# Block scores as one F32R product over 128 rows per head, with stacks of high and low parts built through DRAM

## The chip, the cores and the metric

One Trainium2 chip, all 8 cores, each with two of the 16 images. The time is device microseconds of the slowest core, from the first to the last instruction and what the launch adds around them; lower is better.

## The reference, cut to what matters

A 1x1 convolution attention, four layers of a block-sparse attention with a feed-forward after every second one, and a mixture of experts. The change touches the scores of queries against the means of blocks of four keys, from which both a softmax and the choice of one block per query are made:

```python
q = (x @ Wq).reshape(b, s, H, DH).transpose(0, 2, 1, 3)      # H = 8 heads, DH = 32
kc = kb.mean(3)                                             # means of blocks of C = 4 keys
sc = jnp.einsum('bhsd,bhnd->bhsn', q, kc) * scale
cmask = blk_end[None, :] <= t[:, None]
pc = msoftmax(sc, cmask[None, None])
oc = jnp.einsum('bhsn,bhnd->bhsd', pc, vc)
sel_scores = jnp.where(not_own[None, None], pc, -1.0)
top_idx = jax.lax.top_k(sel_scores, NSEL - 1)[1]
```

## The kernel before, in words

An image's 1024 tokens are two halves, g = 0 and 1, of 128 blocks of 4 tokens. A **segment** is one half of one image in one layer: SEGS = 16, numbered by layer, image, half. A segment has four **tiles** r = 0 to 3 (the r-th token of every block, 128 rows), and a tile two **units** a = 0, 1 of four heads each: 8 units per segment, UNITS = 128. Every engine runs one written-out loop over the units, `for s in range(UNITS + ...)`, and what it does in an iteration stands in a fixed order:

- PE (from L1378): optional projections of place 0; then the scores of unit s + 1 (`score_pair`, L1312 to L1337) around the transposes of e of unit s (L1397); projections of place 1; products with the block values (L1412); place 2; `gather` of unit s - 1 (L1339, products at L1360 and L1365); the ranking products (L1424); place 3. With g = 0 the first pair of heads stands ahead of the transposes, the second behind them; with g = 1 one pair stands behind each of two chunks.
- ACT: copies e_blk, evacuates the projections (all copies have line 1073), `exponentials(s + 1)` (L1136), pv_t, v_sel (L1197), the copies of hot.
- DVE: `candidates` (L1786), `largest(s + 1)` (L1777), add_terms (L1849), sums, selected_products (L1794) and selected_scores (L1800) of unit s - 1, reciprocals.
- POOL works by tiles: own_products (L1517), gate (L1625, which DVE's reciprocals of that tile wait for), weights, terms_of (L999, L1562, L1553), norms (L1527, L1533) and the offset after a feed-forward (L1547). For tile r = 1 of a segment it begins with own_products over four tokens (128x1024).
- SP issues the DMAs. Per segment it waits until the last of the projections qk 3 and vg 3 is evacuated, issues kv_prev (L1046; with g = 1 also one row, L1048), which shifts 127 partitions by one, and waits for it.

The scores of a head are an FP32 product over the 32 rows of the head, lhs qT, rhs k_mean, which holds the means of both halves of an image: 128 columns with g = 0, 256 with g = 1. An FP32 product is two instructions in the trace. Two heads run on different row groups into two banks; the second pair waits for the first (`first_pair`). The mask is added by two bf16 products (L1333).

The projections of the coming segment are placed by HEAD: ht (transposed rows) at unit 4 place 3 of the running segment, qt 0 and qt 1 (queries) in unit 5, kc (block means) in unit 6, the rest up to unit 2 of the coming one; TAIL places what follows a segment (wo, and fht, ff1, ff2 where layer 1 or 3 is left: a "tail" below means such a feed-forward). POOL makes the row norms of a tail after tile r = 0.

The scores of the first unit of a segment are made in the last iteration of the segment before; this is called the handover below. There are 15.

## Time and profile before

| | |
|---|---|
| Time, median of 3 runs | 1139.66 us (1135.85 to 1140.91) |
| Profiled execution, span of its slowest core | 1134.2 us (cores 1125.8 to 1134.2) |
| Median of the runs less that span | 5.5 us |
| PE busy | 1052.4 us, 93% |
| DVE, ACT, POOL busy | 872.6, 756.6, 681.0 us |
| Granted TensorE clock, mean of the cores | 0.978 to 0.983 |
| Units from first to last scores | 94.6 to about 1018 us |

The profiled execution has no time of its own besides its span; what the launch adds is taken from the other runs. Busy time is not the same as being the bound: the engines wait for each other in a ring, and the chain that ended last tells which of them held the others up at each moment.

### The profile page before, as it was taken

What the parts mean: (1) busy time and instruction counts of PE and PEld (TensorE: products, weight loads), DVE (VectorE), ACT (ScalarE), POOL (GpSimd) and SP (SyncE); (2) the same over time, 40 slices, a digit from 0 to 9 for tenths busy, and PEclk for the clock granted to TensorE, in tenths of its full rate; (3) what the DMA queues carried; (4) which work ended last, traced back from release to release, by engine and by line L of the source; (5) the groups of instructions that cost most, each with busy time, mean ns of one, the idle gap of its engine ahead of it and who ended that gap; (6) DMA issues with size and microseconds to landing.
All of it is one profiled execution on the core that took longest, in us unless ns stands there. A gap on an engine that the chain in (4) does not pass through costs nothing.

```text
span 1134.2 us, 22780 instructions; the slowest of 8 cores (1125.8 to 1134.2 us)
## 1 busy us (share of the span) xinstructions
PE 1052.4 (93%) x7524; PEld 729.8 (64%) x7524; DVE 872.6 (77%) x1801; ACT 756.6 (67%) x2365; POOL 681.0 (60%) x1072
## 2 busy tenths in 40 slices
PE   4988999999999999889998999999999998998898
PEld 2755566766676677567766676667666765665676
DVE  4363778797878887878877887888788876788786
ACT  2345687868786868667776777787768775864343
POOL 2112557586758684958676767685768677576310
PEclk9989999999999999999998999999999998998999
DMA  4000000000000000000000000000000000001000
GB/s 128 1 19 28 1 10 2 11 1 11 1 10 1 30 1 11 1 11 1 7 5 6 25 2 11 5 7 2 10 6 6 2 10 1 30 1 56 1 19 20
DMA packets 8034, 14.53 MB, mean 13 GB/s; under 512 B 1208, under 2 KB 3968, under 8 KB 7792
## 3 DMA queue, kind: packets, MB, share of 16 engines
q1 hardware_dynamic: 7920, 13.08, 3.6%
q8 instruction: 63, 1.03, 0.4%
q14 instruction: 51, 0.42, 0.1%
HBM read 6.80 MB, written 2.10 MB: 8 GB/s over the span
## 4 chain that ended last, share of the span: by engine, by line
PE 39%; DVE 30%; ACT 15%; POOL 9%; issue 7%; DMA 1%; SPq 0%; DVEq 0%; POOLq 0%; ACTq 0%
ACT e_tok L1136 7%; PE ps L1365 6%; DVE neg_max L1777 5%; PE ps L1326 4%; PE ps L1397 4%; DVE hot L1786 3%; DVE prod L1794 3%; DVE lg L1800 3%; DVE o_tok L1849 2%; POOL own_prod L1517 2%; DVE kv_part L1026 2%; ACT v_sel L1197 2%; PE ps L1412 2%; PE ps L1490 2%; DVE lg L1856 2%
## 5 line engine op out<-in xcount | busy, mean ns | idle before, releaser
L1136 ACT ACTIVATE e_tok<-ps,neg_max 128x128 f32<-128x128 f32 (+1 forms) x384 | 156.5, 423 | 102.8 <-DVE neg_max L1777 102.8
L1365 PE MATMUL ps<-kv_part,hot 128*128 128x256 f32 x1152 | 188.4, 306 | 0.0
L1365 PEld LDWEIGHTS ps<-kv_part,hot 128*128 128x128 f32 x1152 | 155.2, 190 | 18.2 <-issue 10.4
L1326 PE MATMUL ps<-k_mean,big_a 32*128 32x256 f32 (+1 forms) x1024 | 153.8, 376 | 4.0 <-ACT e_tok L1136 3.4
L1794 DVE TENSOR_TENSOR prod<-ps,qs 128x512 f32<-128x512 f32 x128 | 87.7, 685 | 81.9 <-ACT v_sel L1197 81.4
L999 POOL TENSOR_TENSOR terms<-v_sel,pt 128x512 f32<-128x512 f32 x126 | 146.9, 1226 | 4.9
L1849 DVE TENSOR_REDUCE o_tok<-terms 128x256 f32<-128x1792 f32 (+1 forms) x64 | 141.2, 2207 | 1.1 <-POOL terms L1553 1.1
L1786 DVE TENSOR_SCALAR hot<-e_blk,e_top 128x512 bf16<-128x512 f32 x192 | 100.9, 534 | 36.9 <-ACT e_blk L1073 34.4
L1073 ACT ACTIVATE e_blk<-ps 128x512 f32<-128x512 f32 x192 | 116.5, 633 | 18.2 <-PE ps L1397 17.1
L1397 PE MATMUL ps<-const,e_tok 128*128 128x128 f32 x768 | 123.9, 284 | 0.9 <-ACT hot L1073 0.3
L1326 PEld LDWEIGHTS ps<-k_mean,big_a 32*128 32x128 f32 x1024 | 77.2, 184 | 53.4 <-issue 41.0
L1073 ACT ACTIVATE hot<-ps 128x512 fp32r<-128x512 f32 x192 | 111.2, 626 | 0.0
L1517 POOL TENSOR_TENSOR own_prod<-qs,kv 128x256 f32<-128x256 f32 (+1 forms) x64 | 105.7, 1662 | 5.8 <-ACT kv L1073 5.8
L1397 PEld LDWEIGHTS ps<-const,e_tok 128*128 128x128 f32 x768 | 84.1, 141 | 37.3 <-ACT hot L1073 13.9
L1360 PE MATMUL ps<-kv,hot 128*128 128x256 f32 x384 | 102.9, 391 | 0.0
L1197 ACT ACTIVATE v_sel<-ps 128x512 f32<-128x512 f32 x128 | 79.3, 620 | 21.5 <-PE ps L1365 13.2
L1777 DVE TENSOR_REDUCE neg_max<-ps 128x4 f32<-128x512 f32 (+1 forms) x96 | 90.9, 947 | 0.8 <-PE ps L1333 0.7
L1800 DVE TENSOR_REDUCE lg<-prod 128x16 f32<-128x512 f32 x128 | 87.8, 686 | 4.4
L1562 POOL TENSOR_TENSOR terms<-kv,pt 128x256 f32<-128x256 f32 (+1 forms) x64 | 89.6, 1401 | 0.1
L1625 POOL TENSOR_TENSOR sums<-sums,gates 128x24 f32<-128x24 f32 x64 | 15.0, 235 | 112.7 <-DVE sums L1826 111.7
L1136 ACT ACTIVATE e_tok<-ps,neg_last 128x256 f32<-128x256 f32 (+1 forms) x128 | 52.1, 421 | 41.8 <-DVE neg_last L1777 41.8
L1136 ACT ACTIVATION_READ_ACCUMULATOR e_tok<-ps,neg_max 128x1 f32 x384 | 79.6, 207 | 0.0
(241 smaller groups left out, 2306.2 us busy)
## 6 DMA issues: line engine op xcount, KB each, us to landing
kv_prev<-kv SPq DMA_DIRECT2D x16, 254.0 KB
w<-nsa_w SPq DMA_DIRECT2D x1, 1050.0 KB
w<-nsa_w SPq DMA_DIRECT2D x2, 525.0 KB, 3.7
kv<-x SPq DMA_DIRECT2D x2, 512.0 KB, 7.0
x_store<-v_sel SPq DMA_DIRECT2D x2, 512.0 KB, 2.6
qs<-x_store SPq DMA_DIRECT2D x2, 512.0 KB, 3.2
own_prod<-moe_w SPq DMA_DIRECT2D x2, 512.0 KB, 4.8
out<-kv SPq DMA_DIRECT2D x4, 256.0 KB, 2.0
```

The source lines that it names most:

```text
L999: return engine.tensor_tensor(terms[:, u // CH % 2, a * P:(a + 1) * P, 0:R].rearrange("p (h d) j -> p h j d", h=HC), v_sel[:, u % VSLOTS, ...
L1073: ins = nc.scalar.activation(dst, src, func, **kw)
L1136: nc.scalar.activation(e_tok[:, s % 2, h, 0:n], score(s, h), ACT.Exp, bias=max_of(s)[:, h:h + 1], accum_out=sums[:, t, 0, a * HC + h:a * H ...
L1326: last = nc.tensor.matmul(score(u, h), qT[rows, a, t * P:(t + 1) * P], k_mean[rows, seg // G % 2, a, 0:n], start=pair == 0, stop=False)
L1365: last = nc.tensor.matmul(dst, one, kv_part[:, c, part, a * HC + h, :], start=(c == 0 and part == 0), stop=(c == g and part == PARTS - 1))
L1397: last = nc.tensor.transpose(dst[:, h * P:(h + 1) * P], e_tok[:, s % 2, h, c * P:(c + 1) * P], ident)
L1517: nc.gpsimd.tensor_tensor(own_prod[:, slot:slot + n].rearrange("p j (h d) -> p j h d", h=H), q, keys, ALU.mult).then_inc(own_mul, 1)
L1777: nc.vector.tensor_reduce(max_of(u).rearrange("p (k b) -> p k b", k=PAIRS), scores(u), AX.X, ALU.max, negate=True).then_inc(negmax_ready, 1)
L1786: nc.vector.tensor_scalar(hot0[:, c, :], chunks(e_blk, u)[:, c, :], e_top[:, 0:1], None, ALU.is_ge).then_inc(hot0_ready, 1)
L1794: nc.vector.tensor_tensor(prod[:, u % 2], gathers[:, :, :, 0, :], q.unsqueeze(2).broadcast_to([P, HC, R, DH]), ALU.mult).then_inc(kdot_rea ...
L1800: nc.vector.tensor_reduce(lg[:, t, a * HC:(a + 1) * HC, R:2 * R], prod[:, u % 2], AX.X, ALU.add).then_inc(sel_ready, 1)
L1849: nc.vector.tensor_reduce(o_tok[:, r, :], terms[:, tile % 2, :, 0:terms_count(tile)], AX.X, ALU.add).then_inc(o_ready, 1)
```

## The change

Queries and block means are split into a high part (rounded to F32R by ACT, a second copy out of the same bank) and a low part (POOL: full value minus high part). A stack of 128 rows holds for each head, in four groups of 32 rows, the query parts high, low, high, low and the mean parts high, high, low, low; one F32R product over 128 rows then gives all four part products. Since the groups are other partitions than those on which the parts are made, SP moves them through DRAM: stores of 512 KB per query part and 64 KB x 2 per key part, then four loads per tile into q_stack (two slots) and four per segment into k_stack (four slots), 128 KB each with rows of 512 bytes. The first two units keep the FP32 products. All scores of a unit now stand together, ahead of the transposes with g = 0 and behind the first chunk with g = 1. ht, qt and kc of the coming segment are placed earlier, block_mean one unit earlier. To make room, v_sel has 4 slots for 6, pv_out 2 for 4, prod one for two.

```diff
-VSLOTS = 6
-PVSLOTS = 4
+VSLOTS = 4
+PVSLOTS = 2
+QSLOTS = 2
+STACK = P // DH
...
-        k_mean = sb("k_mean", [P, 2, CH, NBLK])
+        k_mean = sb("k_mean", [P, CH, P])
+        k_high = sb("k_high", [P, CH, P], F32R)
+        k_low = sb("k_low", [P, CH, P])
+        q_low = sb("q_low", [P, CH, BANK])
+        q_stack = sb("q_stack", [P, QSLOTS, H, P], F32R)
+        k_stack = sb("k_stack", [P, 2 * G, H, P], F32R)
...
-        HEAD = (((-4, 3), "ht"), ((-3, 1), "qt 0"), ((-3, 2), "qt 1"), ((-2, 2), "kc"), ((-2, 2), "qk 0"),
+        HEAD = (((-4, 1), "ht"), ((-4, 3), "qt 0"), ((-3, 1), "qt 1"), ((-3, 2), "kc"), ((-2, 2), "qk 0"),
...
+                    def store_queries(k):
+                        sp.wait_ge(q_split, CH * (k + 1))
+                        for part, src in enumerate((q_high(k), q_low[:])):
+                            sp.dma_start(q_store[k % 2, part].rearrange("a p t -> p a t"), src).then_inc(q_stored, 16)
+                    def load_queries(tile):
+                        k, r = divmod(tile, R)
+                        if r == (k == 0):
+                            sp.wait_ge(q_stored, 32 * (k + 1))
+                        if tile >= QSLOTS:
+                            sp.wait_ge(s_ready, CH * (tile - QSLOTS + 1))
+                        for i in range(STACK):
+                            src = q_store[k % 2, i % 2].rearrange("a (h d) (r x) -> d (a h) r x", h=HC, r=R)[:, :, r, :]
+                            sp.dma_start(q_stack[i * DH:(i + 1) * DH, tile % QSLOTS].bitcast(F32), src).then_inc(q_loaded[tile % QSLOTS], 16)
+                    def move_keys(k):
+                        sp.wait_ge(k_split, k + 1)
+                        for part, src in enumerate((k_high[:].bitcast(F32), k_low[:])):
+                            sp.dma_start(k_store[k % 2, part].rearrange("a p n -> p a n"), src).then_inc(k_stored, 16)
+                        sp.wait_ge(k_stored, 32 * (k + 1))
+                        if k >= 2 * G:
+                            sp.wait_ge(s_ready, PER * (k - k % G - G))
+                        for i in range(STACK):
+                            src = k_store[k % 2, i // 2].rearrange("a (h d) n -> d (a h) n", h=HC)
+                            sp.dma_start(k_stack[i * DH:(i + 1) * DH, k_slot(k)].bitcast(F32), src).then_inc(k_loaded, 16)
                     for k in range(SEGS):
                         g = k % G
+                        store_queries(k)
+                        if k:
+                            load_queries(R * k)
+                        move_keys(k)
                         evacuated(sp, max([("qk", k, R - 1), ("vg", k, R - 1)], key=X_USE.get))
...
                         sp.wait_ge(prev_in, 16 * previous_loads(k + 1))
+                        for r in range(1, R):
+                            load_queries(R * k + r)
...
                         elif name == "qt":
-                            out(key, qT[:, n, g * BANK:(g + 1) * BANK], bank, ACT.Copy, scale=SCALE)
+                            if seg:
+                                act.wait_ge(q_stored, 32 * seg)
+                            out(key, qT[:, n, g * BANK:(g + 1) * BANK], bank, ACT.Copy, last=False, scale=SCALE)
+                            out(key, q_high(seg)[:, n].bitcast(F32R), bank, ACT.Copy, scale=SCALE)
...
+                            out(key, k_mean[:], means, ACT.Copy, last=False, scale=1.0 / R)
+                            out(key, k_high[:], means, ACT.Copy, scale=1.0 / R)
...
                             if key[1] >= PVSLOTS:
-                                act.wait_ge(o_ready, key[1] - PVSLOTS + 1)
+                                act.wait_ge(term_ready, TERMED[key[1] - PVSLOTS + 1])
...
+                    def make_scores(u):
+                        if u < FP32_UNITS:
+                            first_scores(u)
+                            return
+                        seg, g, r, a, t = unit(u)
+                        tile = u // CH
+                        pe.wait_ge(exp_ready, HC * u)
+                        if a == 0:
+                            pe.wait_ge(q_loaded[tile % QSLOTS], 16 * STACK * q_loads(tile))
+                        if r == (seg == 0) and a == 0:
+                            pe.wait_ge(k_loaded, 16 * STACK * (seg + 1))
+                        first = k_slot(seg) - g
+                        for h in range(HC):
+                            nc.tensor.matmul(score(u, h), q_stack[:, tile % QSLOTS, a * HC + h, :], k_stack[:, first:first + g + 1, a * HC + h, :],
+                                             start=h < 2, stop=False)
+                        mask_scores(u)
...
                             if ahead and g == 0:
-                                score_pair(s + 1, 0)
+                                make_scores(s + 1)
...
-                                if ahead:
-                                    score_pair(s + 1, c if g else 1)
+                                if ahead and g and c == 0:
+                                    make_scores(s + 1)
...
+                    def split_queries(seg):
+                        if seg:
+                            pool.wait_ge(q_stored, 32 * seg)
+                        for n in range(CH):
+                            evacuated(pool, ("qt", seg, n))
+                            nc.gpsimd.tensor_tensor(q_low[:, n], qT[:, n, seg % G * BANK:(seg % G + 1) * BANK], q_high(seg)[:, n],
+                                                    ALU.subtract).then_inc(q_split, 1)
...
+                        if r == 1 and ahead:
+                            split_queries(seg + 1)
                         if r < 2:
                             own_products(seg, [3 + r])
+                        if r == 1 and ahead:
+                            split_keys(seg + 1)
...
                         dve.wait_ge(v_out, u + 1)
-                        nc.vector.tensor_tensor(prod[:, u % 2], gathers[:, :, :, 0, :],
+                        if u:
+                            dve.wait_ge(sel_ready, u)
+                        nc.vector.tensor_tensor(prod[:], gathers[:, :, :, 0, :],
...
-                        if q == 5 and ahead is not None:
+                        if q == 4 and ahead is not None:
                             block_mean(ahead)
```

## Rows read from the trace of the kernel before

**Rows 1.** The page: busy time of the engines, and the chain by engine and line.
```profile
PE 1052.4 (93%) x7524; PEld 729.8 (64%) x7524; DVE 872.6 (77%) x1801; ACT 756.6 (67%) x2365; POOL 681.0 (60%) x1072
...
PE 39%; DVE 30%; ACT 15%; POOL 9%; issue 7%; DMA 1%; SPq 0%; DVEq 0%; POOLq 0%; ACTq 0%
ACT e_tok L1136 7%; PE ps L1365 6%; DVE neg_max L1777 5%; PE ps L1326 4%; PE ps L1397 4%; DVE hot L1786 3%; DVE prod L1794 3%; DVE lg L1800 3%; DVE o_tok L1849 2%; POOL own_prod L1517 2%; DVE kv_part L1026 2%; ACT v_sel L1197 2%; PE ps L1412 2%; PE ps L1490 2%; DVE lg L1856 2%
```

**Rows 2.** The page's groups: busy us, mean ns, idle before and its releaser.
```profile
L1326 PE MATMUL ps<-k_mean,big_a 32*128 32x256 f32 (+1 forms) x1024 | 153.8, 376 | 4.0 <-ACT e_tok L1136 3.4
...
L1849 DVE TENSOR_REDUCE o_tok<-terms 128x256 f32<-128x1792 f32 (+1 forms) x64 | 141.2, 2207 | 1.1 <-POOL terms L1553 1.1
```

**Rows 3.** Timeline of PE: start us, us, engine, line, operation, instructions merged.
```profile
559.80 1.11 PE L1365 MATMUL ps<-kv_part,hot 128*128 128x256 f32 x8
...
572.13 1.99 PE L1360 MATMUL ps<-kv,hot 128*128 128x256 f32 x8
...
612.73 0.70 PE L1326 MATMUL ps<-k_mean,big_a 32*128 32x256 f32 x4
613.36 0.66 PE L1397 MATMUL ps<-const,e_tok 128*128 128x128 f32 x4
```

**Rows 4.** Timeline of POOL: one operation of 128x512 with two inputs.
```profile
604.25 1.27 POOL L1547 TENSOR_TENSOR xa<-xa,f_all 128x512 f32<-128x512 f32 x1
```

**Rows 5.** Timeline at four handovers: POOL's tile r = 1, next segment's first scores.
```profile
247.62 2.38 POOL L1517 TENSOR_TENSOR own_prod<-qs,kv 128x1024 f32<-128x1024 f32 x1
...
256.21 0.70 PE L1326 MATMUL ps<-k_mean,big_a 32*128 32x256 f32 x4
...
304.27 2.37 POOL L1517 TENSOR_TENSOR own_prod<-qs,kv 128x1024 f32<-128x1024 f32 x1
...
317.07 0.49 PE L1326 MATMUL ps<-k_mean,big_a 32*128 32x128 f32 x4
...
544.54 2.36 POOL L1517 TENSOR_TENSOR own_prod<-qs,kv 128x1024 f32<-128x1024 f32 x1
...
554.01 0.49 PE L1326 MATMUL ps<-k_mean,big_a 32*128 32x128 f32 x4
...
605.48 2.35 POOL L1517 TENSOR_TENSOR own_prod<-qs,kv 128x1024 f32<-128x1024 f32 x1
```

**Rows 6.** Timeline of SP's queue: kv_prev, and what SP issued after waiting for it.
```profile
99.56 0.71 SPq L1046 DMA_DIRECT2D kv_prev<-kv  x1
...
371.26 0.58 SPq L1046 DMA_DIRECT2D kv_prev<-kv  x1
...
384.45 0.35 SPq L1039 DMA_DIRECT2D w<-nsa_w  x1
```

**Rows 7.** Timeline: kv_prev's issue and the scores of a segment's third unit.
```profile
319.94 0.60 SPq L1046 DMA_DIRECT2D kv_prev<-kv  x1
...
330.42 0.49 PE L1326 MATMUL ps<-k_mean,big_a 32*128 32x128 f32 x4
...
557.84 0.60 SPq L1046 DMA_DIRECT2D kv_prev<-kv  x1
...
570.01 0.49 PE L1326 MATMUL ps<-k_mean,big_a 32*128 32x128 f32 x4
```

**Rows 8.** DMA: the queue's share, us to landing by transfer, and the busiest window.
```profile
q1 hardware_dynamic: 7920, 13.08, 3.6%
...
x_store<-v_sel SPq DMA_DIRECT2D x2, 512.0 KB, 2.6
...
own_prod<-moe_w SPq DMA_DIRECT2D x2, 512.0 KB, 4.8
out<-kv SPq DMA_DIRECT2D x4, 256.0 KB, 2.0
...
1026.00:1028.00 2.00, 1.57 (x22) 1.06 (x22) 1.69 (x3) 1.81 (x6) 0.66 (x4) 1.00 1.01 264
```

**Rows 9.** Windows: length; PE, PEld, DVE, ACT, POOL busy; clock; DMA share; GB/s.
```profile
590.00:610.00 20.00, 18.09 (x119) 13.13 (x117) 15.08 (x30) 10.01 (x36) 18.02 (x26) 0.83 0.00 1
```

More of the change, by code:

```diff
@@ L55 @@
 BIAS_PARTS = 3
-VSLOTS = 6
-PVSLOTS = 4
+VSLOTS = 4
+PVSLOTS = 2
+QSLOTS = 2
+STACK = P // DH
+DMA_SCRATCH = 1024
 CWSLOTS = 2
@@ L229, in build, with q_high @@
         q_tok = qs
+        def q_high(seg):
+            side = (seg + 1) % G
+            return big_a[:, :, side * BANK:(side + 1) * BANK]
         gates = sb("gates", [P, T, 3, H])
@@ L244, in build @@
         own_w = sb("own_w", [P, H])
-        prod = sb("prod", [P, 2, HC, R, DH])
+        prod = sb("prod", [P, HC, R, DH])
         neg_best = sb("neg_best", [P, H])
@@ L670, in build @@
         first_pair = sem("first_pair")
+        q_split = sem("q_split")
+        k_split = sem("k_split")
+        q_stored = sem("q_stored")
+        k_stored = sem("k_stored")
+        q_loaded = [sem(f"q{n}_loaded") for n in range(QSLOTS)]
+        k_loaded = sem("k_loaded")
         gates_ready = sem("gates_ready")
@@ L889, in build, with q_loads, k_slot @@
         CHUNKS_BEFORE = [sum(unit(v)[1] + 1 for v in range(u)) for u in range(UNITS + 1)]
+        FP32_UNITS = CH
+        def q_loads(tile):
+            return (tile + QSLOTS - 1) // QSLOTS
+        def k_slot(seg):
+            return G * (seg // G % 2) + seg % G
         def max_of(u):
@@ L1337, in score_pairs, with mask_scores @@
-                    def score_pairs(u):
-                        for pair in range(PAIRS):
-                            score_pair(u, pair)
+                    def mask_scores(u):
+                        g = unit(u)[1]
+                        for b in range(2):
+                            masked = ps[:, b, :].rearrange("p (k x) -> p k x", k=PAIRS)[:, :, g * P:(g + 1) * P]
+                            last = nc.tensor.matmul(masked, identb[:], maskb[:, 0:PAIRS * P].rearrange("p (k x) -> p k x", k=PAIRS),
+                                                    start=False, stop=True)
+                        last.then_inc(s_ready, 1)
@@ new lines, in first_scores @@
+                    def first_scores(u):
+                        seg, g, r, a, t = unit(u)
+                        evacuated(pe, ("qt", seg, a))
+                        evacuated(pe, ("kc", seg, 0))
+                        if u:
+                            pe.wait_ge(exp_ready, HC * u)
+                        for pair in range(PAIRS):
+                            if pair:
+                                pe.wait_ge(first_pair, u + 1)
+                            for h in range(2 * pair, 2 * pair + 2):
+                                rows = slice(h * DH, (h + 1) * DH)
+                                last = nc.tensor.matmul(score(u, h), qT[rows, a, t * P:(t + 1) * P], k_mean[rows, a, :],
+                                                        start=pair == 0, stop=False)
+                            if pair == 0:
+                                last.then_inc(first_pair, 1)
+                        mask_scores(u)
@@ L1375, in _ @@
                         if place == 0:
-                            score_pairs(0)
+                            make_scores(0)
                     pe.wait_ge(x1_ready, G * IMAGES)
@@ L1696, in _ @@
                     pool.wait_ge(const_ready, CONST_READY)
+                    split_queries(0)
+                    split_keys(0)
                     own_products(0, range(3))
@@ L1799, in selected_scores @@
                         dve.wait_ge(kdot_ready, u + 1)
-                        nc.vector.tensor_reduce(lg[:, t, a * HC:(a + 1) * HC, R:2 * R], prod[:, u % 2], AX.X, ALU.add).then_inc(sel_ready, 1)
+                        nc.vector.tensor_reduce(lg[:, t, a * HC:(a + 1) * HC, R:2 * R], prod[:], AX.X, ALU.add).then_inc(sel_ready, 1)
                     def local(tile):
```

43 lines of the change are left out of this document (15 added, 28 removed).

## The prediction

> **What bounds the kernel now.** I read the page first: PE is busy 93% of the span, but only 39% of the chain that ended last is PE, 30% is DVE and 15% ACT [rows 1]. So the unit loop is two things by turns: stretches in which PE runs without a gap, and stretches in which the next unit waits for the round ACT exponentials, PE transposes, ACT copy, DVE maximum. The score products (L1326) are busy 153.8 us [rows 2], yet stand in the chain with 4% of the span, 45 us [rows 1]: most of them are hidden today. Then I read the timelines around the moment at which one segment hands over to the next, because there the change hangs new DMA chains on the loop: when POOL begins its tile r = 1, and when PE begins the scores of the next segment's first unit [rows 5]; and SP's own rows, to see how long its existing transfer kv_prev takes [rows 6].
>
> **The PE part.** A pair of heads over 256 columns occupies PE for 613.36 - 612.73 = 0.63 us, a unit with g = 1 has two pairs, 1.26 us. The F32R products that the gather already makes, over 128 rows and 256 columns, take 1.11/8 = 0.14 us each, so four heads cost 0.56 us: 0.70 us less per unit [rows 3]. For g = 0 the trace has no F32R product with 128 columns. Lower bound 0.14 us each (I take it that fewer columns cost no more), upper bound half of today's 256-column pair, 0.31; today's unit is about 0.84 us (two pairs at two thirds of 0.63), so the gain is between +0.28 and -0.4 us, and I take +0.2. Counted on all 64 + 64 units that is 58 us, but only what lies on the chain counts: 45 us times 0.45 is 20 us, of which I keep 17, since part of it falls into stretches that wait for DMA after the change. The two orders of work differ too: with g = 0 all scores and the mask now stand ahead of the transposes of e, some 0.35 us later for ACT, which is covered as long as DVE's products and sums of the unit before run (about 1.4 us); with that cover gone it costs 0.35 us times 64, 22 us.
>
> On a row and a rule: a single FP32 product over 128 rows and 256 columns takes 1.99/4 = 0.50 us, a pair on two row groups 0.63 [rows 3], so the row groups share about 1.6 times. The Trainium skill (TensorEngine Tiling, Overview) puts the gain of a contract dimension of at most 32 at up to 4 times, and giving the row groups up would forfeit it; by that rule a pair would be 0.50 us and the saving 0.44 us per unit instead of 0.70. The rows decide for 0.70.
>
> **ACT and POOL.** ACT gets three more copies per segment, two of 128x512 and one of 128x256; POOL three subtractions. A POOL operation of 128x512 with two inputs takes 1.27 us [rows 4], so splitting the queries costs 2.5 us and the keys about 0.7. They stand in tile r = 1, ahead of and behind own_products; gate (which DVE's reciprocals wait for) comes 2 to 3 us later than now. I cost that at nothing on the path, since it delays units 6 and 7 of a segment, and the DMA chain below ends later still; if the chain were short, this cover is gone and it costs 15 x 2 to 3 us = 30 to 45 us. The single prod buffer waits for an operation that DVE has just finished in its own order: nothing. The four v_sel and two pv_out buffers make ACT wait for POOL's terms of two tiles back in the unit in which DVE's add_terms waits for the same, and DVE's idle time there is 1.1 us in all [rows 2]: nothing.
>
> **First stall: the keys' way through DRAM.** SP does in order: store the queries' parts, wait, load the first tile's stack, store the keys' parts, wait, load the key stack. From POOL's start of r = 1 in the trace:
> - 2.5 us, both query subtractions;
> - 1 MB stored. One 512 KB transfer lands after 2.6 us, and the busiest window moves 264 GB/s, so another 512 KB is 2.0 us more; with issue 5.0 us [rows 8];
> - four loads issued at about 0.45 us (SP's rows read 0.58 to 0.71 for kv_prev [rows 6], smaller ones less): 1.9 us;
> - keys stored, 256 KB behind these loads, near the 2.0 us of a 256 KB transfer [rows 8]: 3.2 us;
> - four key loads of 128 KB, issue 1.4 and the last landing 2.5: 3.9 us.
> Together 16.5 us; bounds 13.5 (every transfer as fast as the 2.0 row) and 19.5 (each of the four legs as the 4.8 us of the two 512 KB loads in 512-byte rows [rows 8], partly overlapped). Before the change the scores of the next segment came 256.21 - 247.62 = 8.6 us after that start (g = 0), 317.07 - 304.27 = 12.8 (g = 1), and with a feed-forward tail 612.73 - 605.48 = 7.3 (g = 0) and 9.5 (g = 1) [rows 3, 5]. There are 15 handovers: 5 x 7.9 + 4 x 3.7 + 3 x 9.2 + 3 x 7.0 = 103 us.
>
> **Second stall: the queries behind kv_prev.** After the key loads SP issues kv_prev, as now, and then waits for it before load_queries of tiles 1 to 3. From issue at 371.26 until SP passed its wait at 384.45 are 13.2 us [rows 6]. Then the four query loads, 3.9 us: the scores of a segment's third unit (tile 1) can't start before 17.1 us after the issue. The issue itself follows the first unit's scores by 319.94 - 317.07 = 2.9 us (up to 4.3 with a tail). So 20.0 us between the scores of units 0 and 2 of a segment, against 330.42 - 317.07 = 13.4 now; with a tail 557.84 - 554.01 + 17.1 = 20.9 against 570.01 - 554.01 = 16.0 [rows 5, 7]. Per handover 6.6 us in the nine without a tail and 4.9 in the six with one; in the eight that lead to g = 1 today's units are longer (two chunks to transpose), which I estimate at 1.3 us, and so the loss is that much smaller: 4 x 6.6 + 5 x 5.3 + 3 x 4.9 + 3 x 3.6 = 78 us. In segment 0 kv_prev, issued at 99.56 [rows 6], is pushed behind the stores and key loads by about 9 us as well (5.0 and 3.9 from above); with the 6.6 us of a handover that is 16 us.
>
> **Clock.** In 590 to 610 us the granted clock is 0.83 of full, that is 1.2 instead of 2.4 GHz for 6.8 us, in a stretch in which PE stood still for no more than 1.9 us in all [rows 9]. With stalls of 4 to 9 us this will recur at nearly every one. Half clock costs PE at most 3.4 us each time, but in the units right behind a stall only some 0.6 us lie on the path: 30 x 0.6 = 18 us.
>
> **Sum.** 103 + 78 + 16 + 18 - 17 = +198 us on a span of 1134.2, 1332 us. The median of the three runs is 5.5 us above that span, so 1338 us. It is the forecast.
>
> **Rivals.**
> - *The transfers are hidden (the other side).* If the keys arrived within 7 to 9 us of POOL's start of r = 1, and kv_prev plus the query loads within 10 us, no stall is left, and 20 us of score work leave the chain, less a few for POOL: about 1125 us. For it: DMA engines are almost idle (3.6% [rows 8]), and the jobs of the next head are made a unit earlier. Against it: 5 + 3.2 us for two round trips alone, and 13.2 us measured for kv_prev. Faster decides from a sum of both stalls below about 1 us per segment. Chance 0.03; that gain and stall cancel within 0.5%: 0.02.
> - *Only the first stall.* If most of kv_prev's 13.2 us were a wait of its own and it landed in about 3 us, the second stall vanishes: 1134 + 103 + 8 + 9 - 17 + 5.5 = about 1243 us. For it: it moves only 254 KB, and a 256 KB transfer lands in 2.0 us [rows 8]. Against it: SP's row at 384.45. Chance 0.12. By the fit of the Trainium skill (DMA: Bandwidth & Descriptors, fixed cost 2.0 us and bytes over 436 GB/s) kv_prev would land in an estimated 2.6 us; the trace disagrees by a factor of five.
> - *The clock stays low.* If after each of 30 stalls the whole 3.4 us of lost PE time are on the path, 102 instead of 18 us: about 1422 us. For it: PE-bound units follow with g = 1; against it: the loop is not PE-bound with g = 0. Chance 0.09.
> The forecast has 0.74.
>
> **Numbers.** Inside the forecast's case the legs of the first stall are uncertain by 3 us each way (45 us in all), those of the second by 1.5 (22 us), and DVE and POOL may use the stalls to catch up by as much as 2 us per segment (30 us): 1250 to 1400. The lower end is taken down to 1235, to hold the case with one stall, the upper to 1405. A measurement of this kernel tells 0.5% from no change. Slower 0.95, same 0.02, faster 0.03.
>
> **What would show it.** Right: PE idle at the handover, released by DMA into k_stack, 4 to 9 us; again two units later, released by DMA into q_stack; kv_prev still 13 us from issue; score products near 0.14 us each; the granted clock below 1 in most windows of 20 us. Wrong: no PE wait for DMA over 1 us; then the chain would show POOL's sums or DVE, and the time would lie near 1125. The step most likely to fail is the 16.5 us of the key chain.

## The result, and the profile after

The changed kernel takes 1433.2 us (median; 1429.8 to 1444.0), the kernel before 1140.3 beside it: ratio 1.259 [1.253, 1.265], some 294 us slower, where the forecast said 198 and the range ended at 1405. The direction and the two stalls were right, the size was not. To compare runs from different moments, "+x us" below is always (ratio to the kernel before, in the same measurement, less 1) times 1136.5 us, about the usual time of the kernel before.

The page of the changed kernel: busy shares, clock by slice, the DMA queue, the chain by engine and by line, then two groups of instructions and the transfers with median us to landing.

```profile
PE 1057.7 (74%) x7020; PEld 788.3 (55%) x7020; DVE 875.0 (61%) x1801; ACT 780.9 (55%) x2413; POOL 732.7 (51%) x1120
...
PEclk9997789878978797868888698878987888789899
...
q1 hardware_dynamic: 111280, 75.49, 18.0%
...
DMA 29%; PE 24%; DVE 19%; POOL 9%; ACT 7%; SPq 6%; issue 5%; POOLq 0%; DVEq 0%; ACTq 0%
...
L1422 PE MATMUL ps<-k_stack,q_stack 128*128 128x256 f32 (+1 forms) x504 | 103.6, 335 | 210.4 <-DMA q_stack<-q_store 110.3
...
q_stack<-q_store SPq DMA_DIRECT2D x252, 128.0 KB, 2.8
q_store<-big_a SPq DMA_DIRECT2D x16, 512.0 KB, 2.8
q_store<-q_low SPq DMA_DIRECT2D x16, 512.0 KB, 3.7
k_stack<-k_store SPq DMA_DIRECT2D x64, 128.0 KB, 2.6
```

PE is busy about as long as before (1057.7 us against 1052.4 [rows 1]) in a span 296 us longer: it waits. Its busy time did not fall with the cheaper score products (103.6 us against 153.8 [rows 2]), since everything else on it runs at a lower clock, 0.850 on this core where it was 0.98. The chain is now 29% DMA and 6% SP's queue. The queue's share rose from 3.6% [rows 8] to 18%. That is a mean over the whole span; while loads run the engines are much fuller (0.74 in one window below), so it doesn't tell what a single transfer waits for. The clock digits, nearly all 9 before, are mostly 7 to 9.

Four waits that bear on the forecast (us in total, times, longest). Others grew more, such as DVE's for ACT's e_blk (34 to 270 us), but those are the same stalls seen from engines further round the ring.

```profile
PE ps L1422 <- DMA q_stack<-q_store: 110.3, 16, 17.0
PE ps L1422 <- DMA k_stack<-k_store: 98.6, 15, 11.2
ACT e_tok L1205 <- DVE neg_last L1884: 86.5, 32, 6.4
DVE inverse L1945 <- POOL sums L1726: 75.4, 28, 7.8
```

Of the kernel before, the last two.

```profile
ACT e_tok L1136 <- DVE neg_last L1777: 41.8, 20, 3.7
DVE inverse L1836 <- POOL sums L1625: 35.6, 23, 3.1
```

The first two are the stalls of the forecast. Of the last two, the later gate was named there and costed at nothing: DVE's reciprocals wait for it 40 us longer in all. What that costs is taken up below. The longer wait for DVE's last maximum wasn't named.

One handover with a feed-forward tail, the counterpart of 605.48 and 612.73 in [rows 3, 5]. POOL:

```profile
614.01 2.50 POOL L1641 TENSOR_TENSOR q_low<-big_a 128x512 f32<-128x512 f32 x2
616.47 2.36 POOL L1602 TENSOR_TENSOR own_prod<-qs,kv 128x1024 f32<-128x1024 f32 x1
618.78 0.72 POOL L1649 TENSOR_TENSOR k_low<-k_mean,k_high 128x256 f32<-128x256 f32 x1
619.46 0.23 POOL L1726 TENSOR_TENSOR sums<-sums,gates 128x24 f32<-128x24 f32 x1
```

SP's queue:

```profile
616.53 0.38 SPq L1076 DMA_DIRECT2D q_store<-big_a  x1
616.95 0.47 SPq L1076 DMA_DIRECT2D q_store<-q_low  x1
620.70 1.80 SPq L1087 DMA_DIRECT2D q_stack<-q_store  x4
622.55 0.45 SPq L1093 DMA_DIRECT2D k_store<-k_high  x1
623.04 0.47 SPq L1093 DMA_DIRECT2D k_store<-k_low  x1
627.58 1.79 SPq L1099 DMA_DIRECT2D k_stack<-k_store  x4
637.85 0.64 SPq L1109 DMA_DIRECT2D kv_prev<-kv  x1
638.53 4.13 SPq L1111 DMA_DIRECT2D kv_prev<-kv  x1
651.13 1.29 SPq L1087 DMA_DIRECT2D q_stack<-q_store  x3
```

PE, the scores of the segment's first and third unit:

```profile
633.04 1.19 PE L1422 MATMUL ps<-k_stack,q_stack 128*128 128x256 f32 x4 [8.81 <-DMA k_stack<-k_store]
...
657.08 1.19 PE L1422 MATMUL ps<-k_stack,q_stack 128*128 128x256 f32 x4 [5.43 <-DMA q_stack<-q_store]
```

The legs of the keys' way can be read off one under the other: 2.5 us of subtractions (forecast 2.5), 4.2 until the queries are stored (5.0), 1.9 for SP to issue their loads (1.9), 5.0 until the keys are stored (3.2), 5.5 until their loads have landed and PE begins (3.9): 19.0 us against 16.5. Over all handovers it is 15.8 to 19.9, mean 17.6. The second stall: kv_prev issued 4.8 us after the scores (2.9 to 4.3 in the forecast), 13.3 until SP is past it (13.2), 5.9 for the loads behind it (3.9). In both places it is the four loads and a short store behind other transfers that I had priced too low. The four products take 1.19 us here and 0.72 where the clock is full (at 644.09 in the same trace), drain included.

Windows cut where the clock changes: length; PE, PEld, DVE, ACT, POOL busy; clock; DMA share; GB/s.

```profile
584.00:609.00 25.00, 21.13 (x146) 14.89 (x138) 21.63 (x42) 16.39 (x56) 21.79 (x36) 1.00 0.08 20
609.00:624.00 15.00, 11.09 (x43) 7.53 (x43) 6.29 (x15) 6.56 (x24) 14.34 (x17) 0.50 0.29 96
624.00:633.00 9.00, 0.24 (x1) 0.00 (x0) 1.54 (x4) 1.28 (x4) 1.83 (x6) 0.50 0.39 104
633.00:636.00 3.00, 2.96 (x11) 2.51 (x12) 0.00 (x0) 0.42 (x1) 0.00 (x0) 0.50 0.00 0
636.00:653.00 17.00, 13.09 (x100) 9.76 (x98) 12.86 (x25) 12.56 (x45) 5.89 (x9) 1.00 0.11 28
653.00:657.00 4.00, 0.00 (x0) 0.00 (x0) 0.73 (x3) 0.18 (x1) 3.45 (x6) 0.52 0.74 151
657.00:663.00 6.00, 5.24 (x32) 4.12 (x33) 2.68 (x3) 2.57 (x7) 0.00 (x0) 0.50 0.14 41
```

The clock is halved (1.2 GHz for 2.4) twice. The first time it falls at about 609, within an idle time of PE of 1.9 us in the feed-forward tail. In the kernel before it falls in the same tail, for 6.8 us in the window of [rows 9]; here it stays low through the first stall and 3 us beyond it. Between the stalls it is full. It falls again in the second stall and stays low for 6 us beyond it.

### The profile page after: what moved, and what is told of

It reads as the page before. It is cut to its first block, busy times and chain, and to the rows that moved or that the text cites. A ratio compares the mean times of both kernels' runs of the same rounds, so it can differ in the third digit from the quotient of the medians.

```text
span 1430.2 us, 22503 instructions; the slowest of 8 cores (1407.7 to 1430.2 us)
## 1 busy us (share of the span) xinstructions
PE 1057.7 (74%) x7020; PEld 788.3 (55%) x7020; DVE 875.0 (61%) x1801; ACT 780.9 (55%) x2413; POOL 732.7 (51%) x1120
## 4 chain that ended last, share of the span: by engine, by line
DMA 29%; PE 24%; DVE 19%; POOL 9%; ACT 7%; SPq 6%; issue 5%; POOLq 0%; DVEq 0%; ACTq 0%
DMA kv_prev<-kv 14%; DMA q_store<-q_low 4%; DMA q_stack<-q_store 4%; PE ps L1445 4%; DMA k_store<-k_low 4%; DMA k_stack<-k_store 3%; SPq L1087 3%; PE ps L1422 3%; PE ps L1482 3%; POOL q_low L1641 3%; DVE neg_max L1884 3%; DVE kv_part L1056 2%; ACT e_blk L1138 2%; PE ps L1575 2%; PE ps L1562 2%
## 5 line engine op out<-in xcount | busy, mean ns | idle before, releaser
L1422 PE MATMUL ps<-k_stack,q_stack 128*128 128x256 f32 (+1 forms) x504 | 103.6, 335 | 210.4 <-DMA q_stack<-q_store 110.3
L1422 PEld LDWEIGHTS ps<-k_stack,q_stack 128*128 128x128 f32 x504 | 80.8, 225 | 229.8 <-issue 224.1
L1450 PE MATMUL ps<-kv_part,hot 128*128 128x256 f32 x1152 | 198.2, 317 | 0.0
L1450 PEld LDWEIGHTS ps<-kv_part,hot 128*128 128x128 f32 x1152 | 165.7, 202 | 15.5 <-issue 6.6
L1029 POOL TENSOR_TENSOR terms<-v_sel,pt 128x512 f32<-128x512 f32 x126 | 152.7, 1276 | 4.9 <-POOL pt L1760 0.2
L1482 PE MATMUL ps<-const,e_tok 128*128 128x128 f32 x768 | 133.8, 303 | 1.9 <-ACT pv_t L1138 0.9
L1445 PE MATMUL ps<-kv,hot 128*128 128x256 f32 x384 | 124.1, 454 | 1.4 <-DVE prod L1903 1.4
L1497 PE MATMUL ps<-e_blk,vc 128*32 128x128 f32 x1536 | 77.8, 311 | 51.7 <-ACT e_blk L1138 50.9
L1482 PEld LDWEIGHTS ps<-const,e_tok 128*128 128x128 f32 x768 | 104.0, 158 | 18.8 <-issue 3.8
L1497 PEld LDWEIGHTS ps<-e_blk,vc 128*32 128x32 f32 x1536 | 38.2, 118 | 102.2 <-ACT e_blk L1138 97.5
```

The source lines that it names most:

```text
L1029: return engine.tensor_tensor(terms[:, u // CH % 2, a * P:(a + 1) * P, 0:R].rearrange("p (h d) j -> p h j d", h=HC), v_sel[:, u % VSLOTS, ...
L1422: nc.tensor.matmul(score(u, h), q_stack[:, tile % QSLOTS, a * HC + h, :], k_stack[:, first:first + g + 1, a * HC + h, :], start=h < 2, sto ...
L1445: last = nc.tensor.matmul(dst, one.bitcast(F32), kv[:, c, :, :, (a * HC + h) * DH:(a * HC + h + 1) * DH].rearrange("p j k d -> p (j k) d") ...
L1450: last = nc.tensor.matmul(dst, one, kv_part[:, c, part, a * HC + h, :], start=(c == 0 and part == 0), stop=(c == g and part == PARTS - 1))
L1482: last = nc.tensor.transpose(dst[:, h * P:(h + 1) * P], e_tok[:, s % 2, h, c * P:(c + 1) * P], ident)
L1497: last = nc.tensor.matmul(dst[h * DH:(h + 1) * DH, 0:P], vc[:, lo:lo + DH], chunks(e_blk, s)[:, c, h * P:(h + 1) * P], start=(c == 0), sto ...
```

## The experiments

Theory A: two DMA waits per segment, priced as forecast or somewhat higher, and the clock behind them. Theory B, the rival that grew out of the waits above: work costed at nothing (POOL's subtractions, order, buffers) costs too.

### The second stall

**Queries of tile 1 loaded ahead of kv_prev.**

```diff
                         move_keys(k)
+                        load_queries(R * k + 1)
 ...
-                        for r in range(1, R):
+                        for r in range(2, R):
```

> The queries of tile 1 are loaded before kv_prev is issued. Theory A (two DMA chains hold PE at each handover, the second one because the load stands behind the 13 us of kv_prev): PE's waits for DMA into q_stack (110 us in the changed kernel) almost vanish, the scores of units 0 and 2 of a segment come 16 to 17 us apart again instead of 22.5, and the time falls by about 90 us to 1345. Rival B (the loads are slow because the core's DMA engines are loaded, whatever stands ahead of them): the waits move but keep most of their length, at most 20 us are gained.

Measured: 1293.5 us, 1.139 [1.136, 1.141], so 137 us less than the changed kernel. PE's waits for q_stack fell from 110.3 us to 7.4, and the scores of units 0 and 2 of a segment stand 16.3 us apart in the mean, as expected, instead of 22.5. Theory A holds, above its expected size: the 90 us were this shorter distance alone (6.2 us 15 times, 93 us), and some 39 us more came back behind unit 2, where no stall lowers the clock any longer (both from the table under "Why the prediction was wrong").

**kv_prev in two transfers, of 112 and 15 partitions.** Without touching the order.

```diff
-                        sp.dma_start(kv_prev[1:P, g], kv[0:P - 1, g, R - 1]).then_inc(prev_in, 16)
+                        sp.dma_start(kv_prev[1:PREV, g], kv[0:PREV - 1, g, R - 1]).then_inc(prev_in, 16)
+                        sp.dma_start(kv_prev[PREV:P, g], kv[PREV - 1:P - 1, g, R - 1]).then_inc(prev_in, 16)
```

> kv_prev as two DMAs of 112 and 15 partitions in place of one of 127. If the 13 us are owed to the transfer running on a single engine, it lands in about 3 us, the query loads behind it are no longer late, and the time falls by about 90 us as when they are issued ahead. If the 13 us are a delay of SBUF to SBUF copies as such, it stays at 13 us and the time within 1% of 1433.

Measured: 1295.3 us, 1.145 [1.138, 1.151]: the same gain by quite another edit. The 13 us were the shape of one transfer.

**The same cut in the kernel before.**

> The kernel before, with its transfer kv_prev cut into one of 112 partitions and one of 15. In the changed kernel this cut alone gave 138 us. My theory: before the change the same 13 us lie beside the unit loop, since POOL asks for kv_prev only at the end of the segment; so no change within 0.5% (1131 to 1141), with SP past its wait about 4 us after the issue instead of 13.2. Rival: the long transfer cost something already before (POOL's fifth own product waits for it); then 2 to 5 us per segment, 1070 to 1110 us.

Measured: 1.0015 [1.0005, 1.0025], no change. SP's queue in that run:

```profile
371.03 0.51 SPq L1047 DMA_DIRECT2D kv_prev<-kv  x1
371.58 0.83 SPq L1048 DMA_DIRECT2D kv_prev<-kv  x1
372.45 0.55 SPq L1050 DMA_DIRECT2D kv_prev<-kv  x1
374.19 0.35 SPq L1040 DMA_DIRECT2D w<-nsa_w  x1
```

SP is past its wait 3.2 us after the issue, where it took 13.2 before [rows 6]. So a transfer that was four times too slow had cost nothing, as nothing stood behind it that anyone was waiting for.

### The clock

**Idle bf16 products (24 and 20) ahead of PE's two waits**, so that it isn't idle.

```diff
+                        if seg and a == 0 and r == 1:
+                            keep_warm(ps[:, 0, :], WARM_Q)
+                        if seg and a == 0 and r == 0:
+                            keep_warm(ps[:, 0, :], WARM_K)
                         if a == 0:
                             pe.wait_ge(q_loaded[tile % QSLOTS], 16 * STACK * q_loads(tile))
```

> PE runs 20 bf16 products ahead of the wait for the key stack and 24 ahead of the wait for the query stack of tile 1 (about 4.3 and 5.2 us at full clock), into the score banks, whose contents are overwritten. Theory C (about 95 us that the forecast missed are mostly TensorE at 1.2 GHz behind each stall): the granted clock returns from 0.85 to above 0.93, units behind a stall last 2 to 3 us less, and the time falls by 40 to 60 us to about 1380. Rival: only the transfers are longer than forecast; the time stays within 10 us of 1433 or rises by what the products outlast the stalls.

Measured: 1374.4 us, 1.211 [1.208, 1.214], 54 us less than the changed kernel by the ratios, with no transfer moved; the mean clock of the cores, 0.85 to 0.87 before, was 0.94 to 0.95. The forecast had 18 us for the clock.

**The same, ahead of the key wait alone, on top of the queries loaded ahead.**

> The run with the queries of tile 1 loaded ahead of kv_prev (1293.5 us, clock 0.90), with 20 idle bf16 products ahead of PE's wait for the key stack. In the changed kernel warm products ahead of both waits gave 59 us. If half of that belongs to each wait: 1255 to 1270 us and a clock near 0.94. Rival, as with the short chain, where it was 7 us: the wait for the keys costs time and not clock, 1280 to 1293 us, and the 59 us came almost wholly from the second wait.

Measured: 1274.1 us, 1.116 [1.109, 1.123], 26 us less than without the products by the ratios, give or take 8 by the two intervals; the clock 0.925 to 0.949. That is about half of the 54, and leaves some 28 for the second wait, by difference. The median lies a little above the expected 1255 to 1270; the ratio of the usual 1136.5 gives 1268, inside it and below the rival's 1280.

### Work costed at nothing

**No transfers.** Stores, loads and the waits for them are gone, the stacks hold zeros (so the scores are masks only); ACT's copies and POOL's subtractions stay.

```diff
-                        store_queries(k)
-                        if k:
-                            load_queries(R * k)
-                        move_keys(k)
...
-                        for r in range(1, R):
-                            load_queries(R * k + r)
...
-                        if a == 0:
-                            pe.wait_ge(q_loaded[tile % QSLOTS], 16 * STACK * q_loads(tile))
-                        if r == (seg == 0) and a == 0:
-                            pe.wait_ge(k_loaded, 16 * STACK * (seg + 1))
```

> The stores to DRAM and the loads of both stacks are left out, and the waits for them; the stacks stay zero, so the scores are the mask alone. The copies of ACT and the subtractions of POOL stay. By the forecast's terms: 17 us gained by PE, 30 to 45 us lost by POOL's later gate now that its cover is gone: 1153 to 1168. Rival (the splits hide anyway): about 1123. Rival (the order of scores ahead of the transposes costs as well): above 1168.

Measured: 1177.0 us, 1.036 [1.034, 1.037]: +40 us without a single transfer, more than any expectation but the last. Whether stacks of zeros run like stacks of real values was not tested. DVE's wait for the sums stays long.

```profile
DVE inverse L1933 <- POOL sums L1714: 76.2, 28, 7.8
```

**The same without ACT's copies and POOL's subtractions**, that is the score products, their order, the buffers and the earlier jobs alone.

> The changed kernel without anything that feeds the stacks: no stores and loads, no ACT copies, no POOL subtractions; the stacks hold zeros. Left are the F32R score products, their order against the transposes of e, the smaller buffers and the earlier jobs of the next head. My forecast's step for this part is -17 us, so 1116 to 1124 us, and the granted clock near 0.97. Then the three ACT copies and three POOL subtractions per segment, which I costed at nothing, are what takes the kernel without transfers from there to 1177 us, about 55 us. Rival: it is the order of the work with g = 0 and the buffers that cost, 22 us or more, and ACT and POOL only the rest: 1140 to 1165 us.

Measured: 1136.2 us, 0.998 [0.996, 1.001]: neither theory's number. The products' 17 us aren't there, but nothing is lost either; something takes them back.

```profile
DVE inverse L1921 <- POOL sums L1708: 42.4, 23, 4.7
```

**No transfers, but POOL's subtractions behind gate, weights and terms of tile r = 1.**

```diff
-                        if r == 1 and ahead:
-                            split_queries(seg + 1)
...
                         terms_of(tile)
+                        if r == 1 and ahead:
+                            split_queries(seg + 1)
+                            split_keys(seg + 1)
```

> The changed kernel without the transfers (stacks of zeros), as the run that gave 1177 us, but with POOL's three subtractions behind gate, weights and terms of tile r = 1 instead of ahead of the gate. Nothing waits for their result here except the copies of the next segment. If they cost by making the gate late (DVE inverse waits 76 us for POOL's sums in that run, 36 before the change), this gives 25 to 40 us back: 1137 to 1152 us, with DVE's wait for the sums near 36 us. Rival: what costs is that POOL has 4 us more work per segment wherever it stands, or the ACT copies: 1165 to 1180 us.

Measured: 1160.8 us, 1.021 [1.019, 1.023]: the place was worth 16 us, less than expected, though DVE's wait fell to about its length without subtractions, as expected:

```profile
DVE inverse L1932 <- POOL sums L1714: 41.2, 22, 4.7
```

**ACT's copies without POOL's subtractions.**

> The run of the score products alone (1136.2 us) with ACT's three more copies per segment, without POOL's subtractions and without transfers. With both and POOL's work ahead of the gate it was 1177, with POOL's work behind it 1160.8. If the remaining 25 us are the copies (16 x 1.7 us of ACT time, in a loop whose round goes through ACT): 1155 to 1162 us. Rival: they are POOL's load wherever it stands: 1135 to 1142 us.

Measured: 1139.2 us beside 1139.6, 0.998 [0.995, 1.001]. The three copies cost nothing; my expectation put the remaining 25 us on them and was wrong. So all 42 us between this run and the one with everything but transfers hang on POOL's subtractions (ACT's waits for those of the segment before went with them). What of them is left at the late place has a reason that I hadn't thought of. In the run with late subtractions DVE is busy 905 us, in this one 879 and in the one with early subtractions 878. Of these 27 us 22 are two groups of instructions, hot<-e_blk (117 us against 101) and the mask on lg (22 against 15). A stretch of the run with late subtractions, POOL and then DVE:

```profile
633.06 2.51 POOL L1631 TENSOR_TENSOR q_low<-big_a 128x512 f32<-128x512 f32 x2
```

```profile
633.25 1.12 DVE L1907 TENSOR_SCALAR lg<-lg,first_mask 128x32 f32<-128x32 f32 x1
634.41 0.22 DVE L1918 TENSOR_REDUCE smax<-lg 128x8 f32<-128x64 f32 x1
634.55 1.30 DVE L1880 TENSOR_SCALAR hot<-e_blk,e_top 128x512 bf16<-128x512 f32 x1
```

The same two DVE instructions in the run without subtractions:

```profile
602.20 0.24 DVE L1902 TENSOR_SCALAR lg<-lg,first_mask 128x32 f32<-128x32 f32 x1
602.62 0.48 DVE L1875 TENSOR_SCALAR hot<-e_blk,e_top 128x512 bf16<-128x512 f32 x1
```

The small one takes 1.12 us instead of 0.24 and ends about when POOL's first subtraction does (633.06 + 1.25 = 634.31); the large one, 1.30 instead of 0.48, ends 0.3 us after the second does (633.06 + 2.51 = 635.57). So the subtractions hold DVE up at the late place and the gate at the early one. The 16 us between the places are the difference of two costs, not a part of one sum.

**Three edits to the run with the score products alone**, each undoing one companion, and a fourth run with the last two together: the buffers (six v_sel, four pv_out, two prod); the order

```diff
                             if ahead and g == 0:
-                                make_scores(s + 1)
+                                make_scores(s + 1, 0)
...
-                                if ahead and g and c == 0:
-                                    make_scores(s + 1)
+                                if ahead:
+                                    make_scores(s + 1, c if g else 1)
```

(part 0 issues heads 0 and 1, part 1 heads 2 and 3 and the mask); and the jobs of the next head

```diff
-        HEAD = (((-4, 1), "ht"), ((-4, 3), "qt 0"), ((-3, 1), "qt 1"), ((-3, 2), "kc"), ((-2, 2), "qk 0"),
+        HEAD = (((-4, 3), "ht"), ((-3, 1), "qt 0"), ((-3, 2), "qt 1"), ((-2, 2), "kc"), ((-2, 2), "qk 0"),
...
-                        if q == 4 and ahead is not None:
+                        if q == 5 and ahead is not None:
```

> The run of the score products alone (no copies, subtractions or transfers; 1136.2 us) with the buffers of the kernel before: six v_sel, four pv_out, two prod, and DVE's and ACT's old waits; k_stack holds two slots of zeros. I costed the smaller buffers at nothing: no change, 1132 to 1140 us. Rival: they eat the gain of the products: 1117 to 1126 us.

> The run of the score products alone (1136.2 us) with the score products in the order of before: for g = 0 heads 0 and 1 ahead of the transposes of e and heads 2 and 3 with the mask behind them, for g = 1 one pair behind each chunk. My theory now: the order costs what the faster products save; ACT's wait for DVE's last maximum was 41.8 us before and is 64.4 in that run. Then 1117 to 1126 us with that wait near 45. Rival: the order costs nothing, as I forecast, and the products' saving isn't on the path, so 1132 to 1140 us.

> The run of the score products alone (1136.2 us) with the jobs of the next head and DVE's block means at their old places. Theory: no difference, 1132 to 1140 us, since the jobs are the same. Rival: the earlier jobs collide with PE-bound units of the segment and cost 10 us or more: 1117 to 1127 us.

> The run of the score products alone (1136.2 us) with both the order of the score products and the jobs of the next head as before the change. Each alone gave 11 us. If they are different microseconds: 1110 to 1118 us, about 2% faster than before, and my forecast's -17 us for the products holds once its two companions are undone. Rival: both shorten the same wait, the second gives nothing more: 1121 to 1127 us.

| run | us | ratio to before |
|---|---|---|
| score products alone | 1136.2 | 0.998 [0.996, 1.001] |
| buffers back | 1135.8 | 0.999 [0.998, 1.001] |
| order back | 1124.8 | 0.990 [0.987, 0.993] |
| head's jobs back | 1126.0 | 0.991 [0.989, 0.993] |
| order and head's jobs back | 1121.3, before 1139.6 | 0.983 [0.981, 0.986] |

The buffers cost nothing. Order and earlier jobs cost 9.5 and 8.4 us, and together 17: different microseconds. The last run's median is inside the rival's 1121 to 1127, but its ratio, 0.983 of the usual 1136.5, gives 1117.5 and decides for the theory. With both undone the products gain 19 us. What I named as the sign of the order's cost, ACT's wait for DVE's last maximum, did not move (64.4 us before the edit, 65.7 after), so by which wait the order costs stays open. Undoing the jobs did shorten it, to 53.8; its gain lies between unit 2 of a segment and POOL's next tile r = 1, where the run takes 509 us in all instead of 522.

### The length of the keys' way

**kv_prev in two, queries of tile 1 ahead of it, and both stores issued before SP waits for either.**

```diff
                         store_queries(k)
+                        store_keys(k)
                         if k:
                             load_queries(R * k)
-                        move_keys(k)
+                        load_keys(k)
+                        load_queries(R * k + 1)
```

> The changed kernel with kv_prev in two transfers (112 and 15 partitions), the queries of tile 1 loaded ahead of it, and both stores issued before SP waits for either, so that the two round trips through DRAM overlap. The first two alone gave 1293 and 1295 us and overlap almost entirely, since both take away the second stall. The third should take 2 to 3 us out of the 17.6 us of the keys' way, 15 times, and some of the clock: 1235 to 1260 us if the legs of the way simply add up (my theory). Rival: the transfers share the DMA engines, so that two at once take as long as one after the other: 1280 to 1295 us.

Measured: 1250.4 us, 1.101 [1.099, 1.103], 43 us less than with the queries ahead alone, inside the expected range. A handover of that run, SP's queue and PE:

```profile
528.12 0.39 SPq L1077 DMA_DIRECT2D q_store<-big_a  x1
528.55 0.47 SPq L1077 DMA_DIRECT2D q_store<-q_low  x1
531.12 0.36 SPq L1094 DMA_DIRECT2D k_store<-k_high  x1
531.52 0.47 SPq L1094 DMA_DIRECT2D k_store<-k_low  x1
532.34 1.80 SPq L1088 DMA_DIRECT2D q_stack<-q_store  x4
534.24 1.87 SPq L1103 DMA_DIRECT2D k_stack<-k_store  x4
```

```profile
540.85 1.19 PE L1429 MATMUL ps<-k_stack,q_stack 128*128 128x256 f32 x4 [5.02 <-DMA k_stack<-k_store]
```

From the first subtraction (525.60) to the scores are 15.3 us instead of 19.0: the round trips overlap, only the loads behind them (6.6 us) have grown.

**The same with 16 idle products ahead of the key wait.**

> The run with the short chain (kv_prev in two, queries of tile 1 ahead of it, both stores ahead of their waits; 1250.4 us), with 16 idle bf16 products ahead of PE's one remaining wait, that for the key stack. Its mean clock was 0.92. If the clock is a cost of its own (59 us came back in the changed kernel with two such waits): 1215 to 1235 us and a clock of 0.94 or more. Rival: with one wait of 5 us per segment the clock is lost elsewhere, and the products only delay the scores: 1247 to 1260 us.

Measured: 1243.7 us, 1.093 [1.089, 1.097], 9 us less by the ratios, though the clock rose from 0.92 to 0.95. That is between both theories, and the traces hold both: behind the wait, between units 0 and 2, the products gave back 21 us over all handovers, and ahead of it, from POOL's start to the scores, they cost 10 (240 us instead of 229). It is the fastest version here that computes everything, and it doesn't come near the kernel before. Nor could a better one by these parts: with the transfers free, the subtractions late (+24 us), and order and head's jobs undone (-17), it would stand at about +7 us, by adding up. That combination wasn't tried.

## Why the prediction was wrong

Two moments that the forecast used cut every profiled execution into stretches: POOL's start of tile r = 1 (with the subtractions ahead of own_products, where they are), and the first scores of units 0 and 2 of a segment. The table has the sums of the 15 handovers in us, from the timelines of the slowest core; the rest is what lies ahead of the first r = 1 and behind the last.

| run | POOL's r = 1 to unit 0 | unit 0 to unit 2 | unit 2 to POOL's next r = 1 | rest |
|---|---|---|---|---|
| before | 144 | 230 | 506 | 254 |
| score products alone | 129 | 226 | 522 | 258 |
| the same, order and head's jobs back | 138 | 220 | 505 | 256 |
| with ACT's copies | 130 | 224 | 522 | 260 |
| no transfers | 165 | 229 | 522 | 260 |
| no transfers, late subtractions | 133 | 250 | 526 | 253 |
| changed kernel | 264 | 337 | 563 | 266 |
| queries of tile 1 ahead | 262 | 244 | 524 | 259 |
| changed, idle products ahead of both waits | 257 | 313 | 527 | 272 |
| short way | 229 | 239 | 524 | 254 |
| short way, idle products | 240 | 218 | 522 | 258 |

Against the forecast, with its 18 us for the clock put half behind each stall:

| stretch | forecast us | changed less before |
|---|---|---|
| POOL's r = 1 to unit 0, the keys' way | +103 | +120 |
| unit 0 to unit 2, the second stall | +78 + 9 | +107 |
| unit 2 to POOL's next r = 1 | +9 | +57 |
| rest, with segment 0 | +16 | +12 |
| score products, anywhere | -17 | in none of them |
| sum | +198 | +296 |

**Right:** both stalls, where they are, who releases them, and the 13 us of kv_prev. The rival with one stall is out (kv_prev did take 13 us), and so is the one with hidden transfers. The step on POOL's subtractions held too, as far as the runs show. Their 2.5 us are the first leg of the keys' way and so inside the 103. Without transfers, where the forecast said that the cover is gone and 30 to 45 us are lost, they cost 42 by the ratios, 35 of them in the stretch of the keys' way and 5 in the next. With the transfers in place all 15 handovers end in a wait for k_stack, and for the stretch behind unit 2 the runs without transfers show no cost of the subtractions (522 us with and without them). So no run shows a cost of the later gate beside the stall; a changed kernel without subtractions wasn't run. For the same reason the 42 us and the first stall must not be compared with the forecast one by one: both stand in the same stretch.

**The steps that failed**, with what the runs showed:

- *Clock: "only some 0.6 us lie on the path".* This is the largest. Idle products ahead of both waits gave back 54 us by the ratios, 1.8 us for each of the 30 stalls, where 18 were forecast. In the traces they gave back 36 us behind the second stall (2.4 each) and 24 behind the first (1.6 each), and 39 came back behind the second when that stall was taken away. The half clock behind a stall lasted 3 and 6 us in the handover shown, no longer than the 6.8 of the forecast; what was wrong is how much of it lies on the path. The measured 1.8 us lie between the forecast's 0.6 and the rival that put all 3.4 there. All these are lower bounds of the clock's cost, since the products take time as well.
- *Score products, -17.* With order and jobs undone and nothing fed they do gain 19 us by the ratios; in the trace 6 lie in the stretch of the keys' way, 10 between units 0 and 2 and 1 behind. In the changed kernel the first two stretches end in waits for transfers, so there is no gain to be had in them; the forecast had kept its 17 outside them.
- *The jobs placed earlier, costed at nothing.* Unit 2 to POOL's next r = 1 takes 16 to 20 us longer than before in every run that has the earlier jobs and no second stall, and at most 3 longer with the jobs back. By the ratios the jobs cost 8.4 us and the order 9.5, though the forecast held the order "covered as long as DVE's products and sums of the unit before run".
- *The legs.* The keys' way, the step that I called the most likely to fail, took 17.6 us in the mean instead of 16.5: 16 us in all. Four 128 KB loads behind others need 5.5 and 5.9 us from issue to the scores in the handover shown, where I took 3.9 from single transfers, and kv_prev is issued 4.8 us after the scores instead of 2.9. How much of the second stall's 20 us of miss is these legs and how much the clock, no run separates.

For the late place of the subtractions the table agrees with the rows above: 26 us more between units 0 and 2 than with ACT's copies alone, and DVE busy 27 us longer.

The range ended at 1405: the forecast and 45 and 22 us for the legs of the stalls. It had nothing for the clock beyond the 18 us, although the rival priced it at up to 84 us more. With the 36 us by which the clock was missed it would have ended above 1433.

## What to carry to other kernels

A term priced in a rival belongs in the range too: here the clock behind each stall, held at 18 us in the forecast and at 102 in the rival. A gain must be booked by stretches: where a new wait will end the stretch, a saving inside it is gone. And when runs with parts left out are subtracted from each other, see in which stretch each difference lies before it is set against a term of the forecast. Ahead of everything that will queue behind an existing transfer, look at how long that transfer takes: one that was slow and harmless became a stall, and its cut costs a few lines.

## What the runs showed of the hardware

**A transfer of 127 partitions takes four times as long as one of 112 and one of 15 together**: 13.2 us against 3.2 until SP is past its wait, with the same 254 KB [rows 6]. This explains the factor of five between the trace and the estimate in the prediction. The Trainium skill (DMA: Bandwidth & Descriptors, "Why a DMA increments its semaphore by 16 and not by 1") says that a DMA uses the largest number of engines up to 16 that divides the slowest dimension, and that 127 partitions put everything on one; the two runs with the cut agree, though they show the time and not the engines.

**POOL's operation with two inputs held up DVE instructions that have only one tensor as input**, until about the end of POOL's: 1.12 us instead of 0.24, 1.30 instead of 0.48. DVE's reduction in the same stretch wasn't held up (smax 0.22). The Trainium skill (SBUF — State Buffer, Terms) speaks of a pair of ports that DVE and GpSimd share, held for a whole instruction while the other side is blocked; these rows agree. The prediction costed POOL's subtractions without looking at what DVE does beside them; at their early place that made no difference (DVE busy 878 us, 879 without them).

**Idle products that nobody reads made the kernel faster by 54 us** (mean clock 0.85 to 0.87 without them, 0.94 to 0.95 with them), at waits of 4 to 17 us. Where one wait of about 5 us was left they gave only 9: 21 us back behind the wait, less 10 that they cost ahead of it.
